# Where VectorE splits the experts' output biases in the last feed-forward of a four-layer decoder

**Trace summary.** The page is one execution under the profiler, slowest core; times in us unless marked ns, Lnnn a source line. Parts: engine busy times, 40 slices in busy tenths (PEclk is TensorE's granted clock), DMA queues, the critical chain, the costliest instruction groups (busy, mean ns, idle before and its releaser), DMA issues. The chain is left out here.

```text
span 4658.8 us, 71374 instructions
## 1 busy us (share of the span) xinstructions
PE 4154.2 (89%) x26512; PEld 2419.2 (52%) x26512; DVE 2530.5 (54%) x5854; ACT 1851.3 (40%) x3464; POOL 1109.2 (24%) x1253
## 2 busy tenths in 40 slices
PE   6899989989789998998978999899897899899899
PEld 3445458743444545874344454587434445468643
DVE  5656353754665635375466563537546656364654
ACT  2234222647323422263632342226363234223545
POOL 2112022323211202232321120223232112122332
PEclk9999989999999999999999999899999999999999
DMA  3000015000100001500010000150001000024000
GB/s 107 1 4 26 8 54 168 1 20 0 63 1 4 26 8 62 160 1 20 0 63 1 4 26 8 62 159 1 20 0 63 1 4 27 7 81 141 19 1 5
DMA packets 77934, 165.97 MB, mean 36 GB/s; under 512 B 10252, under 2 KB 54028, under 8 KB 74788
## 3 DMA queue, kind: packets, MB, share of 16 engines
q1 hardware_dynamic: 57604, 144.92, 9.2%
q10 hardware_dynamic: 15872, 7.87, 0.6%
q0 software_dynamic: 4096, 8.40, 0.6%
HBM read 145.04 MB, written 16.12 MB: 35 GB/s over the span
## 5 line engine op out<-in xcount | busy, mean ns | idle before, releaser
L230 POOL TENSOR_SCALAR rstd_e<-mean_var 128x4 f32<-128x4 f32 x120 | 27.3, 228 | 1589.2 <-DVE mean_var L196 1588.7
L179 PE MATMUL ps<-ones_bf 128*128 128x512 bf16 x1488 | 381.7, 398 | 5.6 <-DVE arena L366 2.6
L1687 ACT ACTIVATE arena<-ps 77x512 f32<-77x512 f32 x384 | 196.1, 591 | 397.1 <-PE ps L1594 397.1
L2771 PE MATMUL ps<-w_even,w_odd 128*128 128x512 f32 x640 | 303.7, 619 | 2.8 <-issue 2.8
L792 PE MATMUL ps<-xT,w_even 128*128 128x512 f32 (+1 forms) x544 | 261.5, 603 | 0.4
L179 PEld LDWEIGHTS ps<-ones_bf 128*128 128x128 bf16 x1488 | 139.4, 101 | 221.8 <-issue 89.3
L2179 PE MATMUL ps<-arena,w_even 128*128 128x128 f32 x1920 | 234.9, 276 | 4.7 <-issue 4.4
L2179 PEld LDWEIGHTS ps<-arena,w_even 128*128 128x128 f32 x1920 | 224.0, 192 | 5.8 <-issue 5.7
L1880 PE MATMUL ps<-arena,w_odd 128*128 128x512 f32 x512 | 220.4, 593 | 0.0
L867 ACT ACTIVATE arena<-ps,w_even 128x512 f32<-128x512 f32 (+1 forms) x136 | 93.4, 687 | 316.6 <-PE ps L792 316.6
L219 DVE TENSOR_TENSOR y_tok<-ps,x_tok 128x512 f32<-128x512 f32 x64 | 43.9, 687 | 312.0 <-PE ps L730 255.4
(11 more groups left out here) (466 smaller groups left out, 9393.2 us busy)
## 6 DMA issues: line engine op xcount, KB each, us to landing
w_even<-in_w8x SPq DMA_DIRECT2D x120, 512.0 KB, 4.4
w_even<-in_w SPq DMA_DIRECT2D x4, 3313.5 KB, 10.8
w_odd<-in_w SPq DMA_DIRECT2D x4, 2824.5 KB, 9.8
w_even<-in_w SPq DMA_DIRECT2D x4, 2820.0 KB, 10.8
w_odd<-in_w SPq DMA_DIRECT2D x4, 2095.0 KB, 7.6
w_odd<-in_w SPq DMA_DIRECT2D x4, 2048.0 KB, 15.2
w_even<-sorted_rows SPq DMA_DIRECT2D x24, 256.0 KB, 3.7
expert_rows<-arena ACTq DMA_DIRECT2D x24, 256.0 KB, 4.5
```

What stands on the lines that cost most here:

```text
L179: nc.tensor.matmul(bank(k), ones_bf[:, :], ones_bf[:, :].rearrange("p (r k) -> p r k", r=1) .to_broadcast([P, 4, P]), start=True, stop=True)
L1687: nc.scalar.activation(m["PT"][j % 2][:, c, :], bank(2 + c)[0:KC, :], ACT.Exp, scale=scale)\
L2771: nc.tensor.matmul(o, W(L3F, "ew2")[:, p * 384 + m * P:p * 384 + (m + 1) * P], i_hm[g][4 * (j - 1) + p], start=(p == 0), stop=False)
```

**Old kernel.**

- time, median of 3 runs: 4663.68 us (4646.69 to 4678.15)
- profiled execution: 4660.53 us, span 4658.8 us
- granted TensorE clock, mean: 0.954
- TensorE matmuls busy: 4154.2 us (89%)
- VectorE busy: 2530.5 us (54%)
- ScalarE busy: 1851.3 us (40%)
- GpSimd busy: 1109.2 us (24%)

**Computes.**

```python
logits = _gelu(xf @ router_w1 + router_b1) @ router_w2 + router_b2
probs = jax.nn.softmax(logits, axis=-1)
topk_p, topk_i = jax.lax.top_k(probs, K)                  # K = 2 of E = 8
topk_p = topk_p / jnp.sum(topk_p, axis=-1, keepdims=True)
...
for _ in range(ITERS):                                    # ITERS = 2
    ctx = jnp.concatenate([integrated, v], axis=-1)
    shared_ctrl = _gelu(ctx @ shared_w1 + shared_b1) @ shared_w2 + shared_b2
    x_sh, v_sh = _inl(shared_ctrl, integrated, v, mu)
    ...
    ctrl = _experts(ctx_e, flat_idx, expert_w1, expert_b1, expert_w2, expert_b2)
    # _experts: h = _gelu(ctx @ w1[e] + b1[e]); o = h @ w2[e] + b2[e]; taken where idx == e
    x_r, v_r = _inl(ctrl, x_e, v_e, mu)
    x_r = (x_r * flat_w).reshape(-1, K, d).sum(axis=1)
    v_r = (v_r * flat_w).reshape(-1, K, d).sum(axis=1)
    ...
    halt = jax.nn.sigmoid(_gelu(integrated @ halt_w1 + halt_b1) @ halt_w2 + halt_b2)
    integrated = integrated + halt * (x_next - integrated)
    v = v + halt * (v_next - v)
```

**Patch.**

`split_biases` is called between the two calls of `take_spread`, and no longer first. No operation is added, removed or altered.

```diff
+            for g in G:
+                less_max(g)
+            for g in G:
+                select(g)
+            for g in G:
+                to_mean(g)
+            take_spread(0)
             split_biases()
-            for g in G:
-                less_max(g)
-            for g in G:
-                select(g)
-            for g in G:
-                to_mean(g)
-            for g in G:
-                take_spread(g)
+            take_spread(1)
             nc.vector.drain()
             for s in range(4):
                 for j in range(3):
```

More of the change, by code:

```diff
@@ L3031, in take_spread @@
                         .then_inc(i_spread_taken.sem, 1)
-            split_biases()
             for g in G:
@@ L3039, in dve_l3f @@
                 to_mean(g)
-            for g in G:
-                take_spread(g)
+            take_spread(0)
+            split_biases()
+            take_spread(1)
             nc.vector.drain()
```

**Predicted.** TensorE was taken to set the time in the last feed-forward; the front gave nothing, the back cost 4 x 1.9 = 7.6 us at most, about 7 us, making 4671 us, 8 times in 10 between 4655 and 4688 us.

**After the run.** Change in run time: +0.37%.

The changed kernel took 4669.52 us (median of 12 runs, 4647.52 to 4690.41), the kernel before 4648.65 us beside it (median of 12, 4636.05 to 4678.15). The ratio is 1.0037, with a 95% interval of 1.0019 to 1.0055: slower by 17.2 us, 8.8 to 25.6. The profiled execution took 4671.58 us (span 4669.9 us), that of before 4660.53 us.

A forecast was written before the change was run, and what follows sets the result against it.

The forecast's parts named there:

- the release at the front: Router's maximum, exponentials and expert selection start some 2 us earlier; nothing on the chain waits for them, so given nothing.
- the split comes on to the chain at the back: Last feed-forward, once per step: the split delays VectorE's copy of the second group's turned gates, on which TensorE's expansion hangs.
- the split needs 4.70 us there: Between the two groups' copies the split was to last 4.70 us, as it did at the front.
- VectorE idles 2.81 us there: Gap from 4515.57 to 4518.37 before the second group's turned gates; in the first step it looked about 1 us wider.
- each microsecond by which VectorE's copy is late is one for TensorE: TensorE's expansion, the experts' matmuls and ScalarE's copies all hang on VectorE's copy, forecast 1.9 us late.
- my 1.9 us per step: Delay of VectorE's second-group copy, starting at 4520.27 instead of 4518.37; four steps give 7.6 us at most.
- TensorE's clock might add or return a microsecond or two per step: Slow stretch of the first expert matmuls may give back 1 us a step or last 2 us longer.
- nothing later gives the time back: After the late expansion TensorE runs on continuously, so the delay at the back stays in full.

**Why the prediction was right in sign and 10 us short.**

The kernel became slower by 17.2 us (8.8 to 25.6), because the split of the biases, moved between VectorE's two groups of copies, ran at the same time as GpSimd's masks (its products of the hidden layer and the expanded gates) and took 9.95 us in place of 4.70 us. TensorE waited for VectorE's copy of the second group's turned gates, 5.98, 6.69, 5.72 and 5.74 us in the four steps, where it had waited 0.72 us in each: 24.1 against 2.9 us, 21.2 us more. That is more than the 17.2 us measured and inside the interval. One execution of each can't say where the other 4 us are. From the hidden layer's first matmul to VectorE's first turned copy, ahead of the split, the four steps took 68.4 us before and 64.5 us after, with a granted clock of 0.79 and 0.88 in the hidden layer of the last step. The moved order did not do that: with the same order at the front and the split in VectorE's idle time it was 68.1 us. From the second group's expansion to the next step's router, a stretch of over 1100 us with no change in it, they differ by 3 to 8 us either way. With the masks held until the split was over, and nothing else changed, the split took 4.69 us and the kernel 1.0003 of before (0.9986 to 1.0021): this shows the cause.

The prediction was 4671 us, and 4669.52 us was measured; but the kernel before, measured again, had a median of 4648.65 us and not 4663.68 us. The forecast loss was 7 us, not 17 us, and the close hit of the absolute time is luck: the median of the first three runs lay 15 us above the one measured later, and that made up for a loss that was forecast 10 us too small. Point by point:

- That the release at the front is worth nothing, as TensorE is busy with the hidden layer there and waits for no selection: right. With the split in VectorE's idle time just ahead of its first copies, the front released in the same way, the kernel took 0.999 of before (0.997 to 1.001), and in its trace the stretch from the hidden layer to the first turned copy is shorter by 0.3 us in four steps together, and not by 2 us in each. With the split in both places it took 1.0029 (1.0014 to 1.0045), where the changed kernel took 1.0037 (1.0019 to 1.0055).
- That the split comes on to the chain at the back, through the second group's turned copy: right. The chain of waits of the kernel after goes through all nine operations of the split.
- That the split needs 4.70 us there: this is the term that failed. I carried the duration over from a stretch in which GpSimd was idle to one in which it multiplies masks without a pause. The mask's row stood in the trace of before, from 4513.85 on for 17.83 us, across the whole of the gap that I filled:

```profile
4513.85 17.83 POOL L3060 TENSOR_TENSOR w_even<-w_even,arena 128x512 f32<-128x512 f32 x16 [26.49 <-DVE arena L3030]
```

- That VectorE idles 2.81 us there, between the first group's last copy and the second group's turned gates: read from the one step of four in which the gap is narrowest. I had expected a wider one in the first step alone; the other three rows of before have 3.92 to 4.08 us:

```profile
1045.82 0.41 DVE L3026 COPY arena<-ps 24x512 bf16<-24x512 bf16 x1 [3.92 <-PE ps L2738]
...
2206.65 0.41 DVE L3026 COPY arena<-ps 24x512 bf16<-24x512 bf16 x1 [4.06 <-PE ps L2738]
...
3370.62 0.41 DVE L3026 COPY arena<-ps 24x512 bf16<-24x512 bf16 x1 [4.08 <-PE ps L2738]
```

The width of the gap goes with TensorE's clock. In it TensorE runs the four matmuls of line 2764, ahead of the turned gates: they took 3.53, 3.68 and 3.69 us at a granted clock of 0.52 to 0.54 in the first three steps of before, and 2.43 us at 0.80 in the last.

- That each microsecond by which VectorE's copy is late is one for TensorE: not the first 0.6. TensorE also waits for ScalarE's second copy, which in the last step of before ends at 4519.39 while VectorE's ends at 4518.78. With 4 us of gap and 0.6 us behind it, a split of 4.70 us costs next to nothing, and so it was with the masks held. That run had the wide gap in all four steps (3.52 to 3.78 us for the four matmuls in it); for the narrow one, 2.81 and 0.6 us leave an estimated 1.3 us, which no run shows. So my 1.9 us per step was too much for the reason that I gave, and too little for what happened: two errors of opposite sign, the larger one the length of the split.
- That TensorE's clock might add or return a microsecond or two per step: it did not decide. The first eight expert matmuls took 5.65, 5.51, 5.49 and 6.76 us before (timeline) and 6.30, 6.64, 6.12 and 6.13 us after, 1.8 us more in all. Its part was in the width of the gap, above.
- That nothing later gives the time back: it fits, and is not settled. From the late expansion to the last of the experts' matmuls the four steps took 458.2 us before and 460.0 us after, so nothing comes back there. But both kernels with the long split lie a little under their waits: 17.2 us (8.8 to 25.6) for 21.2 us more of wait, and with a split in both places 13.5 us (6.5 to 20.9) for 20.8 us more. Whether a part is given back elsewhere stays open.

**What to carry to other kernels.**

A duration belongs to its surroundings: before moving VectorE work into an idle gap, look at GpSimd's row for the same stretch, and where GpSimd is busy, take it that each small operation between tiles in SBUF, the core's working memory, lasts about as long as one of GpSimd's, and now and then longer. Here the gap just ahead, in which both engines were idle, held the same split, 4.69 us, at no cost that can be measured. And a gap is read from every pass of the loop and from every engine that the next instruction waits for, not from one row and from the releaser that the profile names.

**What the runs showed of the hardware.**

- VectorE and GpSimd slow each other where both work between SBUF tiles. On 24x384 elements, with GpSimd idle and with it multiplying 128x512 f32 tiles: copy f32 0.35 and 0.84 us; cast to bf16 0.35 and 1.15; tensor_tensor with both inputs in SBUF 0.55 and 1.35; tensor_scalar on bf16 0.41 and 1.15. The starts lie 0.92 to 1.43 us apart while the masks run, about the length of one mask (median 1.16 us): in this stretch the two engines take turns, one VectorE operation to one mask. It is no fixed rule. In the kernel before, a tensor_tensor of 128x512 that takes 0.69 us alone ran from 4529.80 to 4532.23, beyond the ends of two masks at 4530.56 and 4531.67:

```profile
4529.80 2.43 DVE L2984 TENSOR_TENSOR arena<-arena 128x512 f32<-128x512 f32 x1
```

- GpSimd loses less, 10.02 us for eight masks against 8.93 us.
- The wait does not show as idle time: the profile adds it to the duration of VectorE's operation, so VectorE looks busy (9.36 of the 9.95 us), with no releaser named.
- What reads PSUM, where TensorE's results land, is spared. VectorE's casts out of PSUM at line 3030 take 0.69 us beside the masks, as without them. In the kernel with the masks held, the masks then ran beside VectorE's later terms, and there an operation with both inputs in SBUF took 1.48 us instead of 0.69, and the one at line 2981 that reads PSUM stayed at 0.69. The same kernel's timeline:

```profile
4516.92 1.48 DVE L3000 SCALAR_TENSOR_TENSOR arena<-arena 128x512 f32<-128x512 f32 x1
...
4518.64 0.69 DVE L2981 SCALAR_TENSOR_TENSOR arena<-ps,arena 128x512 f32<-128x512 f32 x1 [0.24 <-ACT arena L2866]
```

The Trainium skill, page "SBUF — State Buffer", section "Who interferes with whom", states this division: a VectorE instruction contends with GpSimd when it has two SBUF inputs and GpSimd's reads SBUF too, or when it is a copy, cast or tensor_scalar in a mode that uses both ports, and whoever comes first holds the shared ports for its whole instruction. The rows above agree on which operations are hit and which are spared; none of them shows which mode an operation ran in.
